# The output projection of a vision tower in 16-bit halves

## The chip, the cores and the metric

The kernel runs on the 8 cores of one Trainium2 chip. Every core does the same work on 4 of the 32 images; the cores do not talk to each other. The time of a run is the device time of its slowest core in microseconds (us). Before the change three runs took 396.58 (median), 396.2 and 398.47 us.

## The reference

The reference makes, for every image, 256 tokens of 256 features out of a state-space kernel (a Vandermonde sum over 64 states, real part), puts a class token in front, and adds two branches: attention over 16 heads of 64, and a small feed-forward layer. Cut to the part that the change touches:

```
q, k, v = heads(xn @ Wq), heads(xn @ Wk), heads(xn @ Wv)      # xn: layer norm of h, (257, 256) an image
q, k = rmsnorm(q) * q_gamma * 8, rmsnorm(k) * k_gamma * 8
attn = softmax(q @ k.T)
out = (attn @ v).reshape(257, 1024) @ Wo                      # Wo: (1024, 256)
h = h + out
h = h + ffn(layernorm(h))
```

## The kernel before

**Preparation.** `preamble_program` builds the token features in four blocks (`side(k)` on VectorE, the powers in `grow` on GpSimd, the products on TensorE, `features_out` on ScalarE) and sends them through device memory, as they have to change partitions. SyncE's queue loads all weights at the start, wo tenth (L318). Beside it the operands' scales are worked out: ScalarE squares wq, wk and wv with a running sum (L382), TensorE adds the sums up over partitions (L445, behind the class token's projections, L421), VectorE reads that (`operand_scales`, L607 to L609), GpSimd takes the power -1/2 (L729, behind its powers of the block before), VectorE keeps the exponents and multiplies (`operand_roots`, L614 to L616) and only then goes on to `side(1)`. ScalarE then writes the 16-bit high halves of the scaled weights and GpSimd the low halves (L736). `ClassDirections` handles what concerns the class token; it also scales wo in place on ScalarE (L202), once its own fp32 product with wo is done.

**Images.** `schedule()` writes an order of slots by hand: 16 slots (one a head) an image, and in each slot each engine takes, in one fixed order, its attention work, then work at the back of earlier images, then work at the front of the next one. Every engine's queue is in order. Scores come two heads at a time from 16-bit halves in three products (`PARTS`: high x high, high x low, low x high), as do the projections of q, k and v and the values. VectorE reads the scores for a row bound (L1580, whose elementwise result is scratch), ScalarE takes the exponentials one slot later (L1448) into one of four fp32 tiles, TensorE turns them two slots after that (L1255), ScalarE copies the high half (L1464) and VectorE the low half (L1595), and TensorE multiplies with v (L1270). GpSimd takes roots (L1200, L1170), scales keys (L1176) and applies the layer norm's affine part (L1189, L1191).

**Back of an image.** VectorE divides by the softmax sums (L1613); four jobs ot0 to ot3 turn the result, two blocks of 128 columns at a time (TensorE L1404, ScalarE's copy L1525, into an fp32 tile `ot` of all 8 blocks), and `project_output` multiplies it with wo in fp32 (L1376): 8 products for each of 2 token tiles and a closing product for the class token (L1378). `WO_PARTS` spreads them: in slots 6 to 9 of the next image 3, 5, 4 and 4 products of the eights; for the last image 8 in slot 1 of the tail, 2 in slot 3, 6 in slot 5. The ot jobs of an image stand in its slots 13 and 14 and in slots 0 and 4 of the next. VectorE then adds the input (L1762, L1763), normalises, and the feed-forward gates follow (ScalarE L1543, VectorE L1796 to L1806).

Of the kernel before, what the change touches and what calls it, by code (L numbers as in the profile page):

```python
# [154 lines left out]
class ClassDirections:  # L155
# [3 lines left out]
    def __init__(self, nc, ctx, psum, wt):  # L159
# [39 lines left out]
    def scalar(self, act):  # L199

        act.wait_ge(self.class_done, 1)
        self.nc.scalar.activation(self.wt.wo[:, :, :], self.wt.wo[:, :, :], ACT.Copy,  # L202
                                  scale=self.wt.unscale[:, 1:2]).then_inc(self.wo_scaled, 1)

    def vector(self, dve):
# [5 lines left out]
        copy(wt.z[:, :], psum[0][0:HEADS, 0:DIM]).then_inc(self.copied, 1)  # L211
# [9 lines left out]
def preamble_program(nc, psum, wt, ins, tokens, cls):  # L221
# [4 lines left out]
    with ctx:  # L226
# [3 lines left out]
        def sem(name):  # L230
# [37 lines left out]
        sums = sb("sums", [P, 4])  # L268
        total = sb("total", [P, 4])
        root = sb("root", [P, 3])  # L270
# [5 lines left out]
            misc[:, lo:hi] for lo, hi in ((P, P + 3 * PAIRS), (160, 160 + 2 * PAIRS), (176, 180), (184, 186), (188, 189)))  # L276
# [58 lines left out]
        def _(act):  # L335
# [43 lines left out]
            for i, (lo, arrived) in enumerate(((QC, wq_in), (KC, wk_in), (VC, wv_in))):  # L379
# [3 lines left out]
                    accum_out=sums[:, (0, 1, 3)[i]:(0, 1, 3)[i] + 1]).then_inc(sums_ready, 1)  # L383
# [18 lines left out]
        def _(pe):  # L402
# [41 lines left out]
            pe.wait_ge(sums_ready, 4)  # L444
# [14 lines left out]
        def _(dve):  # L459
# [144 lines left out]
            def operand_scales():  # L604

                dve.wait_ge(summed, 1)
                link(copy(total[:, :], sum_cols))  # L607
                link(tt(total[:, 1:2], total[:, 1:2], total[:, 3:4], ALU.add))
                ts(total[:, 0:3], total[:, 0:3], 2.0 ** -80, None, ALU.max).then_inc(total_ready, 1)  # L609

            def operand_roots():
# [20 lines left out]
            def class_vectors():  # L632
# [17 lines left out]
                go(copy(wt.value_scale[:, :], root[:, 1:2]))  # L650
# [14 lines left out]
        def _(pool):  # L665
# [55 lines left out]
            for k in range(BLOCKS):  # L721
# [62 lines left out]
EXP_BUFS, RELU_BUFS = 4, 8  # L784
# [122 lines left out]
class ClassRows:  # L907
# [123 lines left out]
def image_program(nc, psum, wt, tokens, cls, out):  # L1031
# [3 lines left out]
    with ctx:  # L1035
# [44 lines left out]
        cp = sb("cp", [HEADS, SEQ])  # L1080
# [5 lines left out]
        scaled = two("scaled", [P, SEQ])  # L1086
# [791 lines left out]
```

## Time and profile before

| | |
|---|---|
| median of 3 runs | 396.58 us |
| the profiled execution, its time | 397.75 us |
| span of its slowest core (core 3) | 396.0 us |
| busy, share of the span | PE 78%, PEld 58%, DVE 74%, ACT 58%, POOL 33% |
| chain that ended last, by engine | PE 37%, DVE 31%, issue 11%, ACT 8%, POOL 8%, DMA 3% |
| projection (L1376) | PE 30.9 us in 128 instructions |

PE is TensorE's matmuls, PEld its weight loads (they run beside matmuls), DVE is VectorE, ACT ScalarE, POOL GpSimd, SP SyncE. An fp32 matmul of the program stands in the trace as two instructions, a 16-bit one as one. Shares are means over preparation, steady state and tail, which have different limits; the chain tells which work was waited for.

### The profile page before, as it was taken

To read this page: it belongs to the slowest core of one execution; us is meant where nothing else is said; L and a number is where in the kernel's file an instruction comes from. 1 tells how busy PE (TensorE), PEld (TensorE's weight loads), DVE (VectorE), ACT (ScalarE), POOL (GpSimd) and SP (SyncE) were. 2 spreads that over 40 slices of the span, in tenths; PEclk is the share of its full clock that TensorE was granted. 3 is DMA by queue.
4 is the path that set the end of the run, shared out by engine and by line. 5 is a ranking of instruction groups with operands and counts; after the bars stand their busy time and mean duration, and the time that the engine had idled before them with its cause. 6 is when DMAs were issued, how large, how long until landed. Compare 5 with 4: busy or idle time off the path is not lost.

```text
span 396.0 us, 9661 instructions; the slowest of 8 cores (389.5 to 396.0 us)
## 1 busy us (share of the span) xinstructions
PE 309.0 (78%) x3670; PEld 230.1 (58%) x3670; DVE 292.8 (74%) x940; ACT 228.4 (58%) x594; POOL 130.8 (33%) x109
## 2 busy tenths in 40 slices
PE   1797233797799689978997987889898989969842
PEld 1896233343556458666675755667676767846521
DVE  3796999134377977898777589978968997966365
ACT  3832540004267676885844589695579896486123
POOL 2699935031607225072033207203321320100010
PEclk9999998598679999999997999999999999998965
DMA  7992221210000000000000000000000000000000
GB/s 198 232 298 103 55 53 42 53 21 0 2 0 2 2 0 2 2 2 2 0 2 1 2 2 2 2 2 2 26 2 2 2 1 2 28 2 2 0 26 27
DMA packets 13205, 11.92 MB, mean 30 GB/s; under 512 B 8916, under 2 KB 11224, under 8 KB 13032
## 3 DMA queue, kind: packets, MB, share of 16 engines
q1 hardware_dynamic: 13160, 11.32, 10.7%
q8 instruction: 29, 0.48, 0.5%
q14 instruction: 16, 0.13, 0.1%
HBM read 9.21 MB, written 2.10 MB: 29 GB/s over the span
## 4 chain that ended last, share of the span: by engine, by line
PE 37%; DVE 31%; issue 11%; ACT 8%; POOL 8%; DMA 3%; SPq 1%; DVEq 0%; POOLq 0%; ACTq 0%
PE bank L1305 9%; DVE i_scaled L1580 4%; PE bank L1255 4%; PE bank L1270 3%; PE bank L1328 3%; PE bank L1319 3%; DVE i_pt L1595 3%; PE bank L1241 3%; DVE t_first L572 3%; PE bank L1376 3%; DVE bank L574 2%; DVE t_cp L581 2%; DVE i_g L1800 2%; ACT i_e L1448 2%; POOL t_series L699 2%
## 5 line engine op out<-in xcount | busy, mean ns | idle before, releaser
L1448 ACT ACTIVATE i_e<-bank,i_nb,i_rq 128x256 f32<-128x256 f32 x128 | 71.4, 570 | 3.1 <-DVE i_scaled L1580 2.9
L1580 DVE TENSOR_SCALAR_CACHE_REDUCE i_scaled<-bank,i_nrq,i_nru 128x256 f32<-128x256 f32 x128 | 64.2, 538 | 2.3 <-PE bank L1241 2.3
L1305 PE MATMUL bank<-k_w,i_xnt 128*128 128x512 f16 x192 | 51.1, 407 | 7.2 <-DVE i_xnt L1670 6.3
L1464 ACT ACTIVATE i_pt<-bank 128x512 f16<-128x512 f32 x64 | 38.7, 605 | 30.2 <-PE bank L1255 30.2
L1595 DVE TENSOR_TENSOR i_pt<-bank,i_pt 128x512 f16<-128x512 f32 x64 | 44.0, 688 | 15.7 <-ACT i_pt L1464 15.2
L1270 PE MATMUL bank<-i_v,i_pt 128*128 128x64 f16 x768 | 33.8, 195 | 21.3 <-DVE i_pt L1595 15.2
L1200 POOL TENSOR_TENSOR i_rk<-i_ss,k_half 128x16 f32<-128x16 f32 x8 | 23.2, 2904 | 80.0 <-DVE i_ss L1730 80.0
L1270 PEld LDWEIGHTS bank<-i_v,i_pt 128*128 128x128 f16 x768 | 27.7, 99 | 36.1 <-DVE i_pt L1595 28.7
L1255 PE MATMUL bank<-k_consts,i_e 128*128 128x128 f32 x256 | 41.0, 283 | 0.0
L1200 POOL TENSOR_TENSOR i_rq<-i_ss,k_half 128x16 f32<-128x16 f32 x8 | 23.3, 2916 | 39.0 <-DVE i_ss L1674 39.0
L434 PE MATMUL bank<-t_series,t_cp 64*32 64x32 f32 x1024 | 15.5, 237 | 25.7 <-DVE t_cp L581 18.4
L1305 PEld LDWEIGHTS bank<-k_w,i_xnt 128*128 128x128 f16 x192 | 18.8, 104 | 27.7 <-ACT i_ce L1512 4.9
L1170 POOL TENSOR_TENSOR i_rstd<-i_mv,k_half 128x2 f32<-128x2 f32 x8 | 5.6, 697 | 83.2 <-DVE i_mv L1710 42.3
L1376 PE MATMUL bank<-k_wo,d_w_t 128*128 128x256 f32 x128 | 30.9, 384 | 0.0
L434 PEld LDWEIGHTS bank<-t_series,t_cp 64*32 64x32 f32 x1024 | 14.5, 151 | 26.6 <-DVE t_cp L581 18.8
L1241 PE MATMUL bank<-i_kt,i_qt 64*128 64x256 f16 x384 | 27.8, 279 | 2.4 <-DVE i_kt L1692 2.0
L1255 PEld LDWEIGHTS bank<-k_consts,i_e 128*128 128x128 f32 x256 | 27.4, 143 | 0.2
L1448 ACT ACTIVATION_READ_ACCUMULATOR i_e<-bank,i_nb,i_rq 128x1 f32 x128 | 26.9, 210 | 0.0
L1319 PE MATMUL bank<-i_xnt,k_w 128*128 128x256 f16 x192 | 24.7, 283 | 1.3 <-DVE i_v L1684 1.3
L1376 PEld LDWEIGHTS bank<-k_wo,d_w_t 128*128 128x128 f32 x128 | 23.1, 190 | 3.8 <-issue 1.3
L421 PE MATMUL bank<-t_xnc,k_w 128*128 128x1 f32 x96 | 20.6, 352 | 4.5 <-DMA k_w<-wq 4.5
L421 PEld LDWEIGHTS bank<-t_xnc,k_w 128*128 128x128 f32 x96 | 20.6, 333 | 4.8 <-issue 4.8
(252 smaller groups left out, 653.1 us busy)
## 6 DMA issues: line engine op xcount, KB each, us to landing
k_w<-wkv SPq DMA_DIRECT2D x2, 1024.0 KB, 15.9
d_w_t<-wqk_t SPq DMA_DIRECT2D x1, 2048.0 KB, 25.9
k_w<-wq SPq DMA_DIRECT2D x1, 1024.0 KB, 9.2
k_wo<-wo SPq DMA_DIRECT2D x1, 1024.0 KB, 27.8
tokens<-turning SPq DMA_DIRECT2D x4, 256.0 KB, 2.3
x_all<-tokens SPq DMA_DIRECT2D x16, 64.0 KB, 4.3
out<-x_all SPq DMA_DIRECT2D x4, 256.0 KB, 2.2
t_ct<-x SPq DMA_DIRECT2D x1, 512.0 KB, 5.9
```

The source lines that it names most:

```text
L421: last = mm(class_cols[:, j:j + 1], wt.w[:, c, j * P:(j + 1) * P], xnc[:, c:c + 1], start=(c == 0), stop=(c == LC - 1))
L1200: pool.tensor_tensor(dst[:, :, heads_of], ss[:, which, :, heads_of], wt.half[:, 0:TT * 8].rearrange("p (t h) -> p t h", t=TT), ALU.pow).th ...
L1241: ins = mm(score_bank(b, h + half)[:, t * SEQ:(t + 1) * SEQ], qt[par][rows, i, pair, t * P:(t + 1) * P], kt[par][rows, j, pair, :], start= ...
L1255: last = tr(bank[:, lo:lo + P], e[h % EXP_BUFS][:, t, k * P:(k + 1) * P], ident[:, :])
L1270: last = mm(psum[4][:, lo:lo + DH], pt[h % 2][:, i, k, t * P:(t + 1) * P], v[b.parity][:, j, k, h * DH:(h + 1) * DH], start=(n == 0), stop ...
L1305: last = mm(bank[:, :], xnt16[:, i, c, t * P:(t + 1) * P], wt.w16[j][:, c, col:col + 512], start=(n == 0), stop=(n == 5))
L1319: last = mm(bank[:, pr * SEQ:(pr + 1) * SEQ], wt.w16[j][:, c, col:col + P], xnt16[:, i, c, :], start=(n == 0), stop=(n == 5))
L1376: mm(dst, ot[:, c, t * P:(t + 1) * P], wt.wo[:, c, :], start=(c == 0), stop=False)
L1448: run(e[h % EXP_BUFS][:, t, :], score_bank(b, h)[:, t * SEQ:(t + 1) * SEQ], ACT.Exp, scale=rq[b.parity][:, t, h:h + 1], bias=nb[:, t, h:h ...
L1464: run(pt[h % 2][:, 0, :, :].rearrange("p k q -> p (k q)"), psum[TURN_BANK][:, :], ACT.Copy).then_inc(s["phi_ready"], 1)
L1580: ts(scaled[t][:, :], score_bank(b, h)[:, t * SEQ:(t + 1) * SEQ], nrq[:, t, h:h + 1], nru[:, t, h:h + 1], ALU.mult, ALU.min, accum_out=nb[ ...
L1595: tt(lo, psum[TURN_BANK][:, :], hi, ALU.subtract).then_inc(s["pt_copied"], 1)
```

## The change

The products with wo are made of 16-bit halves. wo gets a scale of its own, from the same path as the other scales (a fourth column of sums and roots); ScalarE scales it in place and writes the high half, GpSimd writes the low half. Each ot job now copies the bank twice on ScalarE, to fp32 and to the 16-bit high half, and GpSimd writes the low half from both; the fp32 tile keeps two of the four jobs, so the third and fourth job wait for GpSimd's first and second. A product with wo becomes three 16-bit matmuls, which wait for GpSimd's low half. The scale is taken out again where VectorE adds the input. To make room, the exponentials have three tiles, the scores' scratch output is 16-bit, and some small tiles share memory with others that are no longer used.

```diff
@@ ClassDirections
     def scalar(self, act):
         act.wait_ge(self.class_done, 1)
-        self.nc.scalar.activation(self.wt.wo[:, :, :], self.wt.wo[:, :, :], ACT.Copy,
-                                  scale=self.wt.unscale[:, 1:2]).then_inc(self.wo_scaled, 1)
+        run, wt = self.nc.scalar.activation, self.wt
+        run(wt.wo[:, :, :], wt.wo[:, :, :], ACT.Copy, scale=wt.scale[:, 3:4]).then_inc(self.wo_scaled, 1)
+        act.wait_ge(self.wo_scaled, 1)
+        run(wt.wo16[0][:, :, :], wt.wo[:, :, :], ACT.Copy).then_inc(self.wo_scaled, 1)
+
+    def gpsimd(self, pool):
+        pool.wait_ge(self.wo_scaled, 2)
+        pool.tensor_tensor(self.wt.wo16[1][:, :, :], self.wt.wo[:, :, :], self.wt.wo16[0][:, :, :],
+                           ALU.subtract).then_inc(self.wo_low, 1)
...
-        copy(wt.z[:, :], psum[0][0:HEADS, 0:DIM]).then_inc(self.copied, 1)
+        self.nc.vector.tensor_scalar(wt.z[:, :], psum[0][0:HEADS, 0:DIM], wt.out_scale[0:HEADS, 0:1], None,
+                                     ALU.mult).then_inc(self.copied, 1)
@@ preamble_program, ScalarE
+            act.wait_ge(wo_in, 16)
+            run(wt.wo16[1][:, :, :], wt.wo[:, :, :], ACT.Square, accum_out=sums[:, 3:4]).then_inc(sums_ready, 1)
@@ TensorE
-            pe.wait_ge(sums_ready, 4)
+            pe.wait_ge(sums_ready, 5)
             mm(sum_cols, ones[:, :], sums[:, :], start=True, stop=True).then_inc(summed, 1)
@@ VectorE, operand_roots
                 go(ts(wt.scale[:, 0:2], root[:, 0:2], W_RANGE, None, ALU.mult))
+                go(ts(wt.scale[:, 3:4], root[:, 3:4], W_RANGE, None, ALU.mult))
...
-                go(copy(wt.value_scale[:, :], root[:, 1:2]))
+                link(tt(wt.out_scale[:, :], root[:, 1:2], wt.scale[:, 3:4], ALU.mult))
+                go(nc.vector.reciprocal(wt.out_unscale[:, 0:1], wt.out_scale[:, :]))
+                go(nc.vector.reciprocal(wt.out_unscale[:, 1:2], wt.scale[:, 3:4]))
@@ GpSimd
-                    pool.tensor_tensor(root[:, :], total[:, 0:3], wt.half[:, 0:3], ALU.pow).then_inc(root_ready, 1)
+                    pool.tensor_tensor(root[:, :], total[:, 0:4], wt.half[:, 0:4], ALU.pow).then_inc(root_ready, 1)
@@ image_program
-EXP_BUFS, RELU_BUFS = 4, 8
+EXP_BUFS, RELU_BUFS = 3, 8
...
-        scaled = two("scaled", [P, SEQ])
+        scaled = two("scaled", [P, SEQ], F16)
@@ GpSimd, back_work
+                for name in in_slot(BACKS[b.add], slot, "act"):
+                    if name[:2] == "ot":
+                        back.wait_copied(pool, b, name)
+                        j = int(name[2])
+                        cols, kept = slice(2 * j, 2 * j + 2), slice(2 * (j % 2), 2 * (j % 2) + 2)
+                        pool.tensor_tensor(ot16[1][:, cols, :], ot[:, kept, :], ot16[0][:, cols, :],
+                                           ALU.subtract).then_inc(s["ot_low"], 1)
@@ TensorE, project_output
+                pe.wait_ge(cls.wo_low, 1)
...
-                        mm(dst, ot[:, c, t * P:(t + 1) * P], wt.wo[:, c, :], start=(c == 0), stop=False)
+                        for n, (i, j) in enumerate(PARTS):
+                            mm(dst, ot16[i][:, c, t * P:(t + 1) * P], wt.wo16[j][:, c, :], start=(c == 0 and n == 0),
+                               stop=False)
@@ ScalarE, exponentials and back_job
-                    run(e[h % EXP_BUFS][:, t, :], score_bank(b, h)[:, t * SEQ:(t + 1) * SEQ], ACT.Exp,
+                    run(e[(b.add * HEADS + h) % EXP_BUFS][:, t, :], score_bank(b, h)[:, t * SEQ:(t + 1) * SEQ], ACT.Exp,
...
-                ins = run(ot[:, 2 * j:2 * j + 2, :].rearrange("p c t -> p (c t)"), bank[:, :], ACT.Copy)
+                wait(act, s["ot_low"], b, 4, j + 1 - 2)
+                run(ot[:, 2 * (j % 2):2 * (j % 2) + 2, :].rearrange("p c t -> p (c t)"), bank[:, :], ACT.Copy)
+                ins = run(ot16[0][:, 2 * j:2 * j + 2, :].rearrange("p c t -> p (c t)"), bank[:, :], ACT.Copy)
@@ VectorE, back_work
-                    bs.did(tt(h1[:, 0, :], output_bank(b, 0), x[b.add][:, 0, :], ALU.add))
+                    bs.did(stt(h1[:, 0, :], output_bank(b, 0), wt.out_unscale[:, 0:1], x[b.add][:, 0, :],
+                               ALU.mult, ALU.add))
```

## Rows read from the trace of the kernel before

**Rows 1.** Chain of waits, steady state: start us, us, engine, tile, line, instructions.
```profile
148.37 1.31 PE bank L1319 x12
...
190.31 1.30 PE bank L1376 x6
```

**Rows 2.** Timeline, start: start us, us, engine, line, operation, tiles [idle before <-releaser].
```profile
34.56 0.87 POOL L729 TENSOR_TENSOR t_root<-t_total,k_half 128x3 f32<-128x3 f32 x1
...
83.09 0.75 DVE L1566 BATCH_NORM_STATS2 i_bn<-x_all 128x6 f32<-128x256 f32 x2 [12.54 <-DMA x_all<-tokens]
```

**Rows 3.** Timeline of TensorE, the sums over partitions.
```profile
32.36 0.57 PE L445 MATMUL bank<-t_sums,t_ones 128*128 128x4 f32 x2
```

**Rows 4.** Timeline of SyncE's queue; DMA issues, last us to landing: core 3, core 2.
```profile
5.83 0.66 SPq L318 DMA_DIRECT2D k_wo<-wo  x1
...
k_wo<-wo SPq DMA_DIRECT2D x1, 1024.0 KB, 27.8
...
k_wo<-wo SPq DMA_DIRECT2D x1, 1024.0 KB, 23.4
```

**Rows 5.** Timeline of ScalarE, the last of the three squares.
```profile
21.04 1.89 ACT L382 ACTIVATE k_w<-k_w 128x2048 f16<-128x2048 f32 x1
```

**Rows 6.** Timeline of VectorE around the scales.
```profile
33.84 0.17 DVE L609 TENSOR_SCALAR t_total<-t_total 128x3 f32<-128x3 f32 x1
...
36.09 0.56 DVE L615 TENSOR_SCALAR k_scale<-t_root 128x2 f32<-128x2 f32 x1
```

**Rows 7.** Timeline of ScalarE and GpSimd, class stage and first keys.
```profile
88.22 2.00 ACT L202 ACTIVATE k_wo<-k_wo,k_unscale 128x2048 f32<-128x2048 f32 x1 [12.95 <-PE bank L188]
92.88 0.60 ACT L1507 ACTIVATE i_sq<-bank 128x512 f32<-128x512 f32 x1 [2.66 <-PE bank L1305]
...
97.10 2.91 POOL L1200 TENSOR_TENSOR i_rk<-i_ss,k_half 128x16 f32<-128x16 f32 x1 [8.54 <-DVE i_ss L1730]
```

**Rows 8.** Groups by line and form: count, busy us, mean ns, idle before.
```profile
L1692 DVE SCALAR_TENSOR_TENSOR i_kt<-bank,k_gam,i_kt 128x256 f16<-128x256 f32 x32 | 14.0, 477 | 7.3 <-ACT i_kt L1498 7.3
...
L736 POOL TENSOR_TENSOR k_w<-t_scaled_w,k_w 128x2048 f16<-128x2048 f32 x3 | 12.2, 4079 | 0.0
L1684 DVE TENSOR_TENSOR i_v<-bank,i_v 128x512 f16<-128x512 f32 x16 | 11.0, 688 | 13.2 <-ACT i_v L1483 13.1
L1613 DVE TENSOR_TENSOR d_w_t<-bank,i_rinv 128x512 f32<-128x512 f32 x16 | 10.9, 683 | 0.6 <-PE bank L1270 0.6
...
L1525 ACT ACTIVATE d_w_t<-bank 128x512 f32<-128x512 f32 x16 | 9.6, 598 | 6.1 <-PE bank L1404 6.1
```

**Rows 9.** Timeline of TensorE: behind a group of five products; the last image.
```profile
198.08 0.51 PE L1270 MATMUL bank<-i_v,i_pt 128*128 128x64 f16 x12 [1.00 <-DVE d_w_t L1613]
...
363.05 3.62 PE L1376 MATMUL bank<-k_wo,d_w_t 128*128 128x256 f32 x16
```

**Rows 10.** Timeline of ScalarE behind two copies of turned blocks.
```profile
225.25 0.60 ACT L1483 ACTIVATE i_v<-bank 128x512 f16<-128x512 f32 x1 [0.64 <-PE bank L1305]
...
228.46 0.84 ACT L1498 ACTIVATE i_kt<-bank,k_gam 128x256 f16<-128x256 f32 x2
```

**Rows 11.** Timeline of GpSimd and VectorE, the same pair at two places.
```profile
208.88 2.09 POOL L1176 TENSOR_TENSOR i_ks<-i_ks,i_rk 128x512 f32<-128x512 f32 x2
...
209.03 2.09 DVE L1773 TENSOR_SCALAR turning<-turning,i_mv,i_rstd 128x256 f32<-128x256 f32 x2 [0.46 <-POOL x_all L1221]
...
379.93 0.74 DVE L1773 TENSOR_SCALAR turning<-turning,i_mv,i_rstd 128x256 f32<-128x256 f32 x2 [1.46 <-POOL x_all L1221]
```

**Rows 12.** Timeline of the tail, ScalarE, TensorE, VectorE.
```profile
371.04 0.60 ACT L1525 ACTIVATE d_w_t<-bank 128x512 f32<-128x512 f32 x1 [2.92 <-PE bank L1404]
...
371.36 1.99 PE L1376 MATMUL bank<-k_wo,d_w_t 128*128 128x256 f32 x8
...
375.70 0.42 DVE L1762 TENSOR_TENSOR turning<-bank,x_all 128x256 f32<-128x256 f32 x1 [3.96 <-PE bank L1378]
```

**Rows 13.** Spans of the cores.
```profile
core 2: 394.5 us, clock 0.910
```

More of the change, by code:

```diff
@@ L90, in __init__ @@
         self.w16 = [sb(f"w16_{i}", [P, LC, UC], F16) for i in range(2)]
-        self.scale = sb("scale", [P, 3])
+        self.wo16 = [sb(f"wo16_{i}", [P, PAIRS, DIM], F16) for i in range(2)]
+        self.scale = sb("scale", [P, 4])
+        self.out_scale = sb("out_scale", [P, 1])
+        self.out_unscale = sb("out_unscale", [P, 2])
         self.unscale = sb("unscale", [P, 2])
         self.rms_scale = sb("rms_scale", [P, 2])
-        self.value_scale = sb("value_scale", [P, 1])
         self.w = sb("w", [P, LC, WCOLS])
@@ L267, in preamble_program @@
         ones = sb("ones", [P, P])
-        sums = sb("sums", [P, 4])
-        total = sb("total", [P, 4])
-        root = sb("root", [P, 3])
+        sums = sb("sums", [P, 5])
+        total = sb("total", [P, 5])
+        root = sb("root", [P, 4])
         junk = sb("junk", [P, 3 * LC])
@@ L1107, in image_program @@
         relu = [tokens.turning[:, 2 + i // 4, i % 4 * P:(i % 4 + 1) * P] for i in range(RELU_BUFS)]
-        inner = sb("inner", [P, P])
-        g = two("g", [P, P])
+        spare = cls.blocks[:, :, :, :].rearrange("p a c h -> p (a c h)")
+        inner, g = spare[:, 0:P], [spare[:, P:2 * P], spare[:, 2 * P:3 * P]]
         names = ["var_ready", "rstd_ready", "z_ready", "xn_ready", "front_ready",
@@ L1222, in back_work @@
                                        ALU.add).then_inc(s["hb_ready"], 1)
-            images(pool, nothing, front_work, back_work, pre_work, rows=class_rows.gpsimd)
+            images(pool, nothing, front_work, back_work, pre_work, rows=class_rows.gpsimd, directions=cls.gpsimd)
         @block.tensor
@@ L1254, in transpose_probs @@
                         lo = (k * TT + t) * P
-                        last = tr(bank[:, lo:lo + P], e[h % EXP_BUFS][:, t, k * P:(k + 1) * P], ident[:, :])
+                        last = tr(bank[:, lo:lo + P], e[(b.add * HEADS + h) % EXP_BUFS][:, t, k * P:(k + 1) * P], ident[:, :])
                 last.then_inc(s["pt_ready"], 1)
@@ L1369, in project_output @@
                     dst = output_bank(b, t)
-                    need = f"ot{c // 2}" if c < PAIRS else "pt"
+                    need = c // 2 if c < PAIRS else "pt"
                     if need != turned:
-                        back.wait_copied(pe, b, need)
+                        if need == "pt":
+                            back.wait_copied(pe, b, need)
+                        else:
+                            wait(pe, s["ot_low"], b, 4, need + 1)
                         turned = need
                     if c < PAIRS:
-                        mm(dst, ot[:, c, t * P:(t + 1) * P], wt.wo[:, c, :], start=(c == 0), stop=False)
+                        for n, (i, j) in enumerate(PARTS):
+                            mm(dst, ot16[i][:, c, t * P:(t + 1) * P], wt.wo16[j][:, c, :], start=(c == 0 and n == 0),
+                               stop=False)
                     else:
@@ L1761, in back_work @@
                     back.wait_ready(dve, b, "wo")
[L1762 to L1763 removed]
+                    stt = nc.vector.scalar_tensor_tensor
+                    bs.did(stt(h1[:, 0, :], output_bank(b, 0), wt.out_unscale[:, 0:1], x[b.add][:, 0, :],
+                               ALU.mult, ALU.add))
+                    stt(h1[:, 1, :], output_bank(b, 1), wt.out_unscale[:, 0:1], x[b.add][:, 1, :],
+                        ALU.mult, ALU.add).then_inc(s["back_copied_dve"], 1)
                     bs.settle()
```

22 lines of the change are left out of this document (11 added, 11 removed).

## The prediction

> **What bounds the kernel now.** I read the chain of waits first. After image 0's start it hops between TensorE and VectorE, and an instruction there usually starts where the one before it ends; so no single engine is the bound, and a saving counts only where nobody else is late by as much. Two of its rows give the prices of a projection matmul: twelve 16-bit matmuls of 256 columns take 1.31 us and six fp32 ones 1.30 us [rows 1]. An fp32 product is two such instructions in the trace, so it costs 0.433 us; three 16-bit ones cost 0.327 us. Then I read the chain's start, the preparation. There VectorE builds the token features in four blocks, and the first image cannot begin before the last block has gone out and come back: VectorE sits 12.54 us idle until the tokens land at 83.09 [rows 2]. Between the first and the second block VectorE works out the operand scales, with a root from GpSimd in between at 34.56 [rows 2]. Whatever makes these scales late therefore moves the whole rest of the kernel.
>
> **The change, part by part.**
>
> *Preparation, the scale of wo.* ScalarE now also squares wo, and the matmul that adds up the sums waits for it. Today that matmul starts at 32.36, when the class projections leave TensorE [rows 3]. On core 3 the transfer of wo is issued at 5.83 and lands 27.8 us later, so at 33.63; on core 2 it takes 23.4, which by the same issue time is 29.23 [rows 4]. A square of that size is 1.89 us [rows 5]. Core 3: 33.63 + 1.89 = 35.52, plus 0.57 for the sum matmul [rows 3] = 36.09; today it is done at 32.93. VectorE's reading of it ends at 34.01 today, 1.08 later [rows 6], so at 37.17. GpSimd took the root at 34.56, as its own series had kept it busy: 2.61 us later now. The root is one column wider: sixteen columns take 2.91 us [rows 7], so 0.18. The additional scale multiply costs between 0.17 and 0.56 us, as its two neighbours [rows 6]; I take 0.17, since it is not linked to the one ahead of it, and keep 0.56. Sum on core 3: +3.0 us (up to 3.4), all on the path. Core 2's square ends at 31.12, before 32.36: only +0.35. Behind ScalarE's new wait stand the scaled weights, which wait for the scales anyway. No transfer is added or moved.
>
> *Class stage.* ScalarE scales wo in 2.00 us from 88.22 [rows 7] and then writes the high half, another 2.0: to 92.2, and its next work comes at 92.88. GpSimd then subtracts 2048 columns in 4.08 us [rows 8], to 96.3, and its next work, the root for the keys, comes at 97.10 [rows 7]. Nothing, with 0.7 us of cover at each; without the cover the keys of image 0 wait by the excess, at most 4.08. The class row z is scaled instead of copied: nothing. Four small VectorE operations on scales lie in its 12.54 us of idleness.
>
> *Projection on TensorE.* 64 products save 0.106 us each, 6.8 us if all counted. By the kernel's table each of images 0 to 2 has 3, 5, 4 and 4 products in four slots. After the five, TensorE waits 1.00 us for VectorE [rows 9], so their 0.53 us only lengthens that wait. The others stand in unbroken TensorE work with VectorE waiting for them: 11 x 0.106 x 3 = 3.5 us. In the last image sixteen instructions (8 products) run from 363.05 for 3.62 us [rows 9], with the next values behind them: 0.85. Gain: 4.3 us; ends 0 and 6.8.
>
> *Copies on ScalarE.* Sixteen more of 0.60 us [rows 8]. Most fall in front of idle time, as the first of an image, behind which ScalarE idles 0.64 us until a v job [rows 10]. The second one of an image is different: the scaled keys follow it at once at 228.46 [rows 10], and VectorE needs them. One exposed copy an image: 3 x 0.60 = +1.8; ends 0 and 15 x 0.60 = 9.0. The PSUM bank is held 0.6 us longer; the next job on it comes a slot or more later.
>
> *Low halves on GpSimd.* A quarter of 4.08, 1.02 us each, sixteen times. In a slot they stand ahead of the root for the queries, which then waits for ScalarE's copies; it is used two slots or more later. Their other effect is on VectorE. A pair of tensor_scalar on SBUF data takes 2.09 us while GpSimd scales keys, against 0.74 for the same pair elsewhere [rows 11]: 1.35 us lost per meeting. I take one such meeting on the path, +1.3: the last low half of an image comes in the slot in which VectorE splits the next image's input with such an operation. The ends are 0 and seventeen meetings.
>
> *VectorE.* The residual add becomes a scalar_tensor_tensor: 0.48 instead of 0.42 us from PSUM [rows 8, 12], twice in each of four images, +0.4. The scores' scratch output becomes 16-bit; 16-bit and fp32 results out of PSUM take 688 and 683 ns [rows 8], so nothing, either way within 128 x 0.005 us.
>
> *Three exponential buffers.* Exponentials of head h now need the transposes of head h-3. On ScalarE the copy of these same transposes stands ahead of them in program order already, so the wait is implied: nothing. The tiles that now share memory have no new wait either.
>
> *Tail.* The last turned pair reaches ScalarE at 371.04. Two copies end at 372.24, GpSimd ends at 373.26. Today twelve fp32 instructions and two closings run from 371.36 to 375.70 [rows 12]: 12 x 0.217 = 2.60 and 1.74 for the closings. After: 373.26 + 12 x 0.109 + 1.74 = 376.31, +0.6. The ends are 0 and +1.2, if the low half takes as long as 1.02 and 0.6 more.
>
> *Sum for core 3:* 3.0 - 4.3 + 1.8 + 1.3 + 0.4 + 0.6 = +2.8 on the profiled 397.75 (a span of 396.0 and 1.75 around it). That execution is 1.17 above the median of 396.58. On a core like core 2 the sum is +0.2, and core 2 is only 1.5 us shorter [rows 13]; the time is that of the slowest core, so I take +2.4 on the median: **399.0 us**.
>
> **Rivals.**
>
> *Faster: the landing does not decide.* If on the cores that end last wo lands in time, 0.35 replaces 3.0. With the gain of 4.3 and losses between none and the 4.1 taken above, the time is 392.6 to 396.7; with all 6.8 of gain it would be 390.1. For it: core 2's landing. Against it: the core that ended last is one with the late landing. Chance 0.28, of which 0.13 lies below 392.6.
>
> *Slower: GpSimd holds VectorE up.* The place is SBUF during the sixteen low halves; the price is 1.35 us per meeting [rows 11]; it decides from the third meeting on the path, at 399.0 + 2 x 1.35 = 401.7, and with six it is 405.8. For it: the one meeting in the trace held both instructions. Against it: what VectorE does most, the scores and the splits into halves, takes one operand from PSUM. Chance 0.16.
> The Trainium skill, GPSIMD Engine Reference, section Key points, says that GpSimd shares its SBUF interfaces with VectorE and contends with VectorE instructions in a two-port mode or with two SBUF inputs; by that rule the gates' accumulations, which have two SBUF inputs, would be held as well, and the case would be the likely one. The trace agrees for the pair in rows 11.
>
> *The gain stays inside.* If TensorE's shorter projection only lengthens its waits for VectorE, as after the group of five [rows 9], the 4.3 is lost: 399.0 + 4.3 = 403.3. This is also the case in which the change does not do what it says, the 16-bit products not being shorter in place. For it: the interleaving of the engines; against it: the twelve 16-bit matmuls with loads of their own in rows 1. Chance 0.11.
>
> **How the numbers follow.** The forecast has a chance of 0.45 and its own range 397.0 to 401.0, by the two kinds of core and the terms' nearer ends. What a measurement can tell from no change is 1%, 4.0 us: 392.6 and 400.5. Faster: 0.13 of the first rival. Slower: 0.16 and 0.10 of the other two, and 0.07 of the forecast's upper end: 0.33. The rest, 0.54, is within 1%. The range leaves out one in ten below and one in ten above: 393.5 to 403.5.
>
> **What would show it.** In the changed profile: the sum matmul starting 3 us later on a core with wo landing past 31 us, and the tokens' landing moved alike; projection groups of 9, 15 and 12 instructions at 0.109 us; ScalarE's second copies with idle time behind three of four; VectorE's tensor_scalar times beside GpSimd's sixteen subtractions; TensorE idle for some 1 us before the last products. The prediction is wrong if the scales come no later, if GpSimd's low halves hold VectorE many times, or if another stage moves by more than a microsecond.

## The result, and the profile of the changed kernel

The changed kernel takes 403.98 us (402.56 to 406.07 in four runs) against 396.86 us of the kernel before in the same job: ratio 1.0177, 95% interval [1.0123, 1.0232]. I had said 399.0 us and a range that ended at 403.5, so the change is slower by more than I allowed for. Some executions are in a slower state; ratios leave these out, and as the profiled execution of wo_early (below) is one of them, its falls are not counted.

The profiled execution took 403.86 us. The first view is the list of the cores: span, and mean granted clock of TensorE.

```profile
core 0: 394.5 us, clock 0.910
...
core 3: 402.0 us, clock 0.908
core 4: 397.6 us, clock 0.898
...
core 6: 393.7 us, clock 0.917
```

Over the eight cores the mean span rose from 393.0 to 395.8 us, by 2.8; the longest rose from 396.0 to 402.0. That the mean rise equals my sum for core 3 is luck: on the mean of the cores the images start 0.5 us earlier, where the sum had 3.0 later, and two falls of TensorE's clock that the sum did not have, described below, add 1.8 and 1.0. So I compared stage by stage and core by core. As a ruler I took the start of each of ScalarE's 64 copies of turned exponentials (line 1495; line 1464 before), sixteen an image, counted 0 to 15. A *step* is the time from one copy to the next and has the number of the copy that it leads to. On core 3 the images changed by +0.9, -2.2, +2.3 and +4.4 us and the tail by +0.7. On core 0 image 3 changed by +0.5 only. The kernel before is not free of low clock either: from 212 to 220 us its core 3 has 0.52 and 0.63 in two stretches of 4 us, the changed kernel's 0.58 and 1.00, and most of the -2.2 is that (1.3 us at step 9 of image 1).

**Image 3, the place where core 3 loses most.** The next fence is ScalarE's timeline on core 3 (start us, us, engine, line, operation, tiles, count). The second copy stands ahead of the exponentials:

```profile
340.73 0.60 ACT L1557 ACTIVATE d_w_t<-bank 128x512 f32<-128x512 f32 x1 [2.20 <-PE bank L1435]
341.22 0.59 ACT L1558 ACTIVATE d_w_t<-bank 128x512 f16<-128x512 f32 x1
341.70 0.57 ACT L1479 ACTIVATE i_e<-bank,i_nb,i_rq 128x256 f32<-128x256 f32 x1
```

TensorE's timeline at the same place, with the idle time and its releaser in brackets:

```profile
343.33 0.83 PE L1266 MATMUL bank<-i_kt,i_qt 64*128 64x256 f16 x12
344.94 0.72 PE L1295 MATMUL bank<-i_v,i_pt 128*128 128x64 f16 x12 [0.78 <-DVE d_w_t L1646]
345.47 1.09 PE L1280 MATMUL bank<-k_consts,i_e 128*128 128x128 f32 x4
```

The values matmuls waited 0.78 us for VectorE. Four transposes of exponentials then took 1.09 us, and in the kernel before 0.64. That kernel's wait at this place is shorter by the exponentials' delay:

```profile
344.15 0.51 PE L1270 MATMUL bank<-i_v,i_pt 128*128 128x64 f16 x12 [0.29 <-DVE d_w_t L1613]
344.49 0.64 PE L1255 MATMUL bank<-k_consts,i_e 128*128 128x128 f32 x4
```

The view of windows shows why the transposes slowed: for each stretch its length, the busy time of PE, weight loads, DVE, ACT and POOL, and then TensorE's granted clock (1.00 is 2.4 GHz, 0.50 is 1.2; a value between is the mean of a stretch that holds both). Changed kernel, core 3:

```profile
337.00:343.00 6.00, 6.00 (x82) 5.37 (x82) 5.36 (x21) 2.87 (x8) 3.04 (x3) 1.00 0.13 45
343.00:345.00 2.00, 1.22 (x19) 0.75 (x18) 1.58 (x4) 1.58 (x6) 0.05 (x1) 1.00 0.00 0
345.00:349.00 4.00, 4.00 (x42) 3.61 (x44) 2.93 (x10) 0.60 (x1) 0.00 (x0) 0.51 0.02 4
349.00:355.00 6.00, 6.00 (x54) 4.76 (x53) 0.76 (x2) 2.50 (x8) 0.00 (x0) 0.50 0.00 0
355.00:361.00 6.00, 3.67 (x39) 2.80 (x36) 4.69 (x17) 6.00 (x18) 1.16 (x1) 0.50 0.00 0
361.00:367.00 6.00, 6.00 (x33) 2.63 (x32) 5.01 (x18) 5.77 (x18) 0.00 (x0) 0.62 0.01 4
367.00:372.00 5.00, 5.00 (x53) 3.75 (x52) 2.38 (x7) 1.42 (x3) 1.15 (x1) 1.00 0.00 0
```

Behind the wait the clock is at 1.2 GHz for some 20 us (16 us in full, then about three quarters of a stretch of 6). The kernel before is at 1.00 there until 354 and then at 0.72 in one stretch of 6 us. The steps 9, 10 and 11 of image 3 are longer by 0.65, 1.66 and 2.08 us on core 3, and by as much on core 4; on the other six by 0.0, 0.0 and 0.48. Core 0 has the same wait (0.79 us, at 341.24) and keeps its clock behind it:

```profile
341.00:347.00 6.00, 5.76 (x90) 4.98 (x92) 4.00 (x13) 2.60 (x8) 0.00 (x0) 1.00 0.01 3
```

I call this the *fall in image 3*. What decides between two cores with the same wait, no row shows. There is a sign of the fall in the three executions of the change that were not profiled: their longest cores have a mean clock of 0.882 to 0.887. In short_second_copy, pool_high, last_first_pair_short and class_row_fill (below), whose profiles show no such fall, no core of any run behind the ratio is under 0.89.

**Image 2.** Behind the group of five products (now fifteen 16-bit matmuls) TensorE on core 3 waits for the exponentials and then for VectorE:

```profile
263.01 0.27 PE L1406 MATMUL bank<-k_wo,i_ot_low 128*128 128x256 f16 x1
264.22 0.83 PE L1266 MATMUL bank<-i_kt,i_qt 64*128 64x256 f16 x12 [0.93 <-ACT i_e L1479]
266.11 0.51 PE L1295 MATMUL bank<-i_v,i_pt 128*128 128x64 f16 x12 [1.05 <-DVE d_w_t L1646]
266.46 1.02 PE L1280 MATMUL bank<-k_consts,i_e 128*128 128x128 f32 x4
```

The kernel before:

```profile
265.86 0.83 PE L1241 MATMUL bank<-i_kt,i_qt 64*128 64x256 f16 x12 [0.43 <-ACT i_e L1448]
267.75 0.51 PE L1270 MATMUL bank<-i_v,i_pt 128*128 128x64 f16 x12 [1.06 <-DVE d_w_t L1613]
```

The shorter projection has gone into the first wait, the one for ScalarE (0.43 to 0.93). I had said that it would lengthen the second, the one for VectorE [rows 9], and that one stays. The windows of the changed kernel show what I had not said at all:

```profile
261.00:265.00 4.00, 3.07 (x38) 2.42 (x33) 3.54 (x14) 4.00 (x13) 0.00 (x0) 1.00 0.00 0
265.00:269.00 4.00, 2.94 (x23) 1.82 (x22) 3.86 (x16) 2.87 (x9) 2.10 (x1) 0.69 0.00 0
269.00:273.00 4.00, 4.00 (x29) 3.25 (x28) 2.40 (x10) 1.32 (x5) 0.84 (x1) 0.50 0.02 4
273.00:277.00 4.00, 4.00 (x44) 2.97 (x43) 2.47 (x8) 1.74 (x6) 0.00 (x0) 0.95 0.00 0
```

The kernel before has 1.00 in all four stretches. Steps 5 and 6 are longer by 0.4 to 0.7 and by 1.6 to 1.8 us on six of eight cores, by nothing on cores 6 and 7: the *fall in image 2*, 2.1 to 2.4 us. (Core 7 loses 1.8 us at step 9 instead.)

**Preparation.** TensorE, ScalarE and GpSimd on core 2, where wo landed late:

```profile
32.98 1.91 ACT L396 ACTIVATE k_wo<-k_wo 128x2048 f16<-128x2048 f32 x1 [10.13 <-DMA k_wo<-wo]
35.04 0.59 PE L458 MATMUL bank<-t_sums,t_ones 128*128 128x5 f32 x2 [2.38 <-ACT k_wo L396]
36.38 1.03 POOL L745 TENSOR_TENSOR t_root<-t_total,k_half 128x4 f32<-128x4 f32 x1 [1.93 <-DVE t_total L622]
```

The delay that I forecast exists, but on core 3, the longest, wo landed early this time: the same square began at 29.43, the sum matmul at 32.18 without a wait, the root at 34.26 (34.56 before, rows 2). Over the eight cores the root starts between 33.8 and 36.4. In other runs with the same preparation the longest cores are late ones: in the profile of class_row_fill (below) the root starts at 37.6 to 38.6 on cores 1, 2 and 6, the tokens come at 84.5 to 85.6 there and at 80.5 to 82.5 on the others, and these three cores are the longest. In short_second_copy the longest core has its root at 38.1.

**Tail**, core 3, against rows 12:

```profile
376.88 0.59 ACT L1558 ACTIVATE d_w_t<-bank 128x512 f16<-128x512 f32 x1
377.55 1.15 POOL L1240 TENSOR_TENSOR i_ot_low<-d_w_t 128x512 f16<-128x512 f32 x1 [4.95 <-ACT d_w_t L1558]
378.75 0.39 PE L1406 MATMUL bank<-k_wo,d_w_t 128*128 128x256 f16 x2 [1.21 <-POOL i_ot_low L1240]
381.63 0.48 DVE L1796 SCALAR_TENSOR_TENSOR turning<-bank,k_out_unscale,x_all 128x256 f32<-128x256 f32 x1 [4.55 <-PE bank L1409]
```

From the last copy of exponentials to the end it is 29.14 us on the mean of the cores, 28.43 before: +0.7.

**GpSimd and VectorE**, groups by line (count, busy us, mean ns, idle before), changed kernel and then kernel before:

```profile
L1836 DVE SCALAR_TENSOR_TENSOR d_blocks<-turning,k_cols,d_blocks 128x128 f32<-128x128 f32 x56 | 18.8, 364 | 0.1
L1240 POOL TENSOR_TENSOR i_ot_low<-d_w_t 128x512 f16<-128x512 f32 x16 | 18.5, 1157 | 96.9 <-ACT d_w_t L1558 96.9
...
L1832 DVE TENSOR_SCALAR d_blocks<-turning,k_cols 128x128 f32<-128x128 f32 x4 | 1.9, 483 | 3.7 <-ACT turning L1576 3.7
```

```profile
L1800 DVE SCALAR_TENSOR_TENSOR i_g<-turning,k_cols,i_g 128x128 f32<-128x128 f32 x56 | 18.3, 352 | 0.2
L1796 DVE TENSOR_SCALAR i_g<-turning,k_cols 128x128 f32<-128x128 f32 x4 | 1.4, 342 | 1.6 <-ACT turning L1543 1.6
```

The gates' accumulations and their first operations lose 0.5 us each in all, and each loss is one meeting with a low half. A first operation takes 0.91 us beside one, the other three 0.34 to 0.35; an accumulation near 319.6 us takes 0.98, where 0.35 is usual:

```profile
355.63 1.16 POOL L1240 TENSOR_TENSOR i_ot_low<-d_w_t 128x512 f16<-128x512 f32 x1 [12.58 <-ACT d_w_t L1558]
355.96 0.91 DVE L1832 TENSOR_SCALAR d_blocks<-turning,k_cols 128x128 f32<-128x128 f32 x1 [3.24 <-ACT turning L1576]
```

So a meeting costs 0.56 or 0.63 us here, not 1.35, and among these 60 operations there are two. The Trainium skill, GPSIMD Engine Reference, section Key points, says that GpSimd shares its SBUF interfaces with VectorE and contends with instructions in a two-port mode or with two SBUF inputs. These rows agree with that in sign; the price is about a microsecond of VectorE's time in the whole kernel.

### The profile page after: what moved, and what is told of

Read it like the earlier page. It is cut to its first block, busy times and chain, and to the rows that moved or that the text cites. A ratio compares the mean times of both kernels' runs of the same rounds, so it can differ in the third digit from the quotient of the medians.

```text
span 402.0 us, 9854 instructions; the slowest of 8 cores (392.4 to 402.0 us)
## 1 busy us (share of the span) xinstructions
PE 309.6 (77%) x3734; PEld 230.6 (57%) x3734; DVE 295.0 (73%) x943; ACT 239.4 (60%) x613; POOL 153.5 (38%) x126
## 4 chain that ended last, share of the span: by engine, by line
PE 38%; DVE 30%; issue 10%; ACT 9%; POOL 8%; DMA 3%; SPq 1%; DVEq 0%; POOLq 0%; ACTq 0%
PE bank L1330 8%; PE bank L1280 4%; DVE i_scaled L1613 4%; PE bank L1295 4%; PE bank L1353 3%; PE bank L1344 3%; PE bank L1266 3%; PE bank L1406 3%; DVE i_pt L1628 3%; DVE t_first L585 3%; DVE bank L587 2%; DVE t_cp L594 2%; DVE d_blocks L1836 2%; ACT i_e L1479 2%; POOL t_series L715 2%
## 5 line engine op out<-in xcount | busy, mean ns | idle before, releaser
L1613 DVE TENSOR_SCALAR_CACHE_REDUCE i_scaled<-bank,i_nrq,i_nru 128x256 f16<-128x256 f32 x128 | 64.3, 540 | 1.5 <-PE bank L1266 1.4
L1330 PE MATMUL bank<-k_w,i_xnt 128*128 128x512 f16 x192 | 52.0, 413 | 7.3 <-DVE i_xnt L1703 5.0
L1240 POOL TENSOR_TENSOR i_ot_low<-d_w_t 128x512 f16<-128x512 f32 x16 | 18.5, 1157 | 96.9 <-ACT d_w_t L1558 96.9
L1295 PE MATMUL bank<-i_v,i_pt 128*128 128x64 f16 x768 | 35.1, 198 | 21.5 <-DVE i_pt L1628 15.2
L1295 PEld LDWEIGHTS bank<-i_v,i_pt 128*128 128x128 f16 x768 | 28.7, 101 | 36.7 <-DVE i_pt L1628 28.1
L1280 PE MATMUL bank<-k_consts,i_e 128*128 128x128 f32 x256 | 43.3, 295 | 0.0
L1330 PEld LDWEIGHTS bank<-k_w,i_xnt 128*128 128x128 f16 x192 | 19.0, 105 | 28.2 <-issue 5.8
L1266 PE MATMUL bank<-i_kt,i_qt 64*128 64x256 f16 x384 | 28.4, 284 | 3.1 <-DVE i_kt L1725 2.0
L1280 PEld LDWEIGHTS bank<-k_consts,i_e 128*128 128x128 f32 x256 | 29.0, 149 | 0.2
L1406 PE MATMUL bank<-k_wo,d_w_t 128*128 128x256 f16 x128 | 23.4, 285 | 1.2 <-POOL i_ot_low L1240 1.2
L1266 PEld LDWEIGHTS bank<-i_kt,i_qt 64*128 64x128 f16 x384 | 17.1, 98 | 12.2 <-issue 4.7
```

What stands on the lines that cost most here:

```text
L1266: ins = mm(score_bank(b, h + half)[:, t * SEQ:(t + 1) * SEQ], qt[par][rows, i, pair, t * P:(t + 1) * P], kt[par][rows, j, pair, :], start= ...
L1280: last = tr(bank[:, lo:lo + P], e[(b.add * HEADS + h) % EXP_BUFS][:, t, k * P:(k + 1) * P], ident[:, :])
L1295: last = mm(psum[4][:, lo:lo + DH], pt[h % 2][:, i, k, t * P:(t + 1) * P], v[b.parity][:, j, k, h * DH:(h + 1) * DH], start=(n == 0), stop ...
L1330: last = mm(bank[:, :], xnt16[:, i, c, t * P:(t + 1) * P], wt.w16[j][:, c, col:col + 512], start=(n == 0), stop=(n == 5))
L1406: mm(dst, ot16[i][:, c, t * P:(t + 1) * P], wt.wo16[j][:, c, :], start=(c == 0 and n == 0), stop=False)
L1613: ts(scaled[t][:, :], score_bank(b, h)[:, t * SEQ:(t + 1) * SEQ], nrq[:, t, h:h + 1], nru[:, t, h:h + 1], ALU.mult, ALU.min, accum_out=nb[ ...
```

## The experiments

Theory 1: the clock falls at new waits of TensorE, in image 2 behind the shorter projection, in image 3 behind ScalarE's second copy. Theory 2: the scales come late. Theory 3: ScalarE's copies or GpSimd's low halves cost this much by themselves. Times of one job are against that job's own kernel before (398.2, 399.4 and 398.8 us in the three jobs), so the ratios are what to compare. The changed kernel was measured in four runs of a job of its own, so a difference between its ratio and another carries some 2.5 us either way. The table counts the cores with each fall in the profiled execution, and gives image 3's median length over the cores (copy 0 to copy 15).

| kernel | ratio, 95% | fall in image 2 | fall in image 3 | image 3, us |
|---|---|---|---|---|
| before | 1 | 0 | 0 | 54.2 |
| changed | 1.0177 [1.0123, 1.0232] | 6 | 2 | 54.7 |
| four_products | 1.0178 [1.0143, 1.0212] | 0 | 5, and 2 in part | 60.3 |
| before_narrow | 0.9932 [0.9910, 0.9955] | 4 | 0 | 52.5 |
| wo_early | 1.0132 [1.0089, 1.0175] | not counted | not counted | not counted |
| short_second_copy | 0.9998 [0.9974, 1.0023] | 7 | 0 | 52.5 |
| fill_slot7 | 1.0104 [1.0073, 1.0135] | 0 | 2 | 53.8 |
| pool_high | 0.9992 [0.9965, 1.0018] | 3 | 0 | 52.9 |
| last_first_pair_short | 1.0019 [1.0002, 1.0036] | 4 | 0 | 53.3 |
| before_second_copy | 1.0055 [1.0017, 1.0093] | 0 | 0 | 55.4 |
| class_row_fill | 1.0056 [1.0024, 1.0088] | 7 | 0 | 54.8 |
| halves_last_image | 0.9976 [0.9944, 1.0008] | 0 | 0 | 53.5 |
| short_low | 1.0100 [1.0066, 1.0133] | 7 | 4 | 56.1 |
| before_three_buffers | 1.0000 [0.9971, 1.0029] | 0 | 0 | 54.0 |

**four_products.** The product of the two low halves is added.

```diff
-for n, (i, j) in enumerate(PARTS):
+for n, (i, j) in enumerate(PARTS + ((1, 1),)):
```

> The changed kernel with a fourth 16-bit product (low half by low half) in every group of the output projection, so that TensorE's projection is about as long as the fp32 one (64 products x 0.11 us more, of which some 4.3 us stood on the path by my own sum). Theory 1, the clock: what the shorter projection saves is given back because TensorE then waits longer for VectorE behind the groups and its granted clock falls to 1.2 GHz in places where it stayed at 2.4 before; with the longer projection those falls go away in image 2 (0.67 to 0.50 becomes 1.00 between 263 and 273 us on core 3) and the time stays at 401 to 405 in spite of the added work. Theory 2, the weights' scales come late, and theory 3, ScalarE's second copies and GpSimd's low halves: the clock is a by-product, the added work comes on top, 407 to 409.

As long a projection as in fp32, and not slower than the change: the time theory 1 gave. That the two ratios agree to a ten-thousandth is chance, as image 2 is 1.6 us shorter on the median and image 3 is 5.6 us longer. The fall in image 2 is gone on all cores, and the wait ahead of it is back at 0.40 (core 0):

```profile
262.99 0.83 PE L1266 MATMUL bank<-i_kt,i_qt 64*128 64x256 f16 x12 [0.40 <-ACT i_e L1479]
...
342.61 0.77 PE L1295 MATMUL bank<-i_v,i_pt 128*128 128x64 f16 x12 [0.78 <-DVE d_w_t L1646]
```

The second line is the wait of image 3, unchanged, and there the clock fell on more cores than in the change. A longer projection therefore doesn't help image 3; that fall has another cause.

**before_narrow.**

```diff
-mm(dst, ot[:, c, ...], wt.wo[:, c, :], ...)
+n = DIM if c == 0 else 184
+mm(dst[:, 0:n], ot[:, c, ...], wt.wo[:, c, 0:n], ...)
```

> The kernel before with its fp32 products of pairs 1 to 7 cut to 184 of 256 columns (pair 0 whole), so that TensorE's projection takes three quarters of its time as in the change, and nothing else of the change is there; part of the projection is left out. Theory 1, the clock: the saving is taken back where TensorE then waits for VectorE, and its clock falls behind the groups of five products: 395 to 398, no faster than before. Theories 2 and 3 (scales, copies, low halves eat the saving): without them the whole saving of my sum shows, 392 to 393.

This kernel leaves out 72 of 256 columns of the products of seven of eight pairs. It is 2.7 us faster (0.0068 x 398): more than theory 1 said, less than the whole 4.3. The shorter projection alone, with no copies, no scales and no GpSimd, makes TensorE's wait 1.03 us and brings the fall in image 2 on four of eight cores:

```profile
260.92 0.83 PE L1241 MATMUL bank<-i_kt,i_qt 64*128 64x256 f16 x12 [1.03 <-ACT i_e L1449]
```

**wo_early.** The line that issues wo's transfer is moved up by two transfers.

> The changed kernel with the transfer of the output weights issued ahead of the row vectors and of the transposed query and key weights, so that it lands some microseconds sooner. Theory 2, late scales: the cores whose transfer landed at 26 us start the images up to 2 us sooner, and if one of them is the slowest the time falls to 401 to 402.5. Theory 1: the slowest core was not held there, 403 to 405.

The root now starts at 33.7 to 34.5 us on all cores, where it was 33.8 to 36.4 in the change. The ratio is lower by 0.0045, and the two intervals overlap. On the 396.86 of the kernel before it gives 402.1 us, which is in the range of theory 2, with an interval that reaches into that of theory 1 (400.4 to 403.8). With no late scales the kernel is still 3.5 to 6.9 us slower than before, so they are not what made the change slow; whether they add nothing or some us, this run doesn't settle.

**short_second_copy.**

```diff
-run(ot16[0][...], bank[:, :], ACT.Copy)
+n = 2 * SEQ if b.add == 0 else 32
+run(ot16[0][...][:, 0:n], bank[:, 0:n], ACT.Copy)
```

> The changed kernel whose ScalarE copies only 32 of 512 columns of the high halves in images 1 to 3 (image 0 whole; the other columns keep image 0's values), so that the second copy costs some 0.4 us less each time. Theory 1: six exposed steps of 0.48 go, and with the late copy of the last image's first pair goes the wait in the class rows behind which the clock fell on two cores (4.4 us there): 397 to 400. Theory 3 with ScalarE's copies as the whole cause: 400 to 401, clock rows unchanged. Theory 2: 402 to 404, as only the preparation matters.

The whole slowdown goes, 7.1 us by the ratios, though the copies' own exposed time in images 1 to 3 is 1.65 us (0.10 + 0.19 + 1.36, from the steps below) and 0.43 in the tail. No core has the fall in image 3; seven still have the one in image 2, and the time is that of the kernel before. TensorE's wait in image 3 is down to 0.38 us. So image 3 sets the loss.

**last_first_pair_short.** The same for one copy in sixteen, that of the first two pairs of the last image.

> The changed kernel whose ScalarE copies only 32 of 512 columns of the high halves for the first two pairs of the last image; all other second copies are whole. Theory: this one copy (0.48 us at the eighth step of the last image) starts the fall of the clock that costs 4.4 us on some cores: image 3 at 54.2 on all cores, none at 58.6, and the time 399 to 400.5. Rival, any of the copies in the last image starts it, or it is the sum of all copies: a third or more of the cores keep 58, time 402 to 404.

Ratio 1.0019: one copy of 0.59 us was worth 6.3 us, give or take 2.3; the fall and the copy's own 0.48 together are 4.4 by the steps. On core 1 TensorE waits half as long (its timeline), and the clock stays:

```profile
346.56 0.51 PE L1295 MATMUL bank<-i_v,i_pt 128*128 128x64 f16 x12 [0.38 <-DVE d_w_t L1647]
```

The windows of the same core:

```profile
345.00:351.00 6.00, 5.62 (x88) 4.56 (x86) 4.51 (x13) 3.42 (x13) 0.00 (x0) 1.00 0.01 3
```

**class_row_fill.** The copy stays; TensorE is only given something to do in the wait.

```diff
 scores(b, slot)
+if b.add == BATCHES - 1 and slot == 12:
+    for n in range(7):
+        mm(psum[5][:, 32:DIM], wt.wo16[0][:, n, 0:P], wt.wo16[0][:, n, 32:DIM], start=True, stop=True)
```

> The changed kernel, second copies whole, with seven 16-bit matmuls of 224 columns (0.09 us each, results not used) put in front of the wait of the last image's class rows in which TensorE stood 0.78 us for VectorE before its clock fell. Theory, the wait itself brings the fall: no core shows the 4.4 us between the ninth and eleventh step, image 3 at 53.7 to 54.7 on all cores, the copy's own 0.48 stays; 399 to 400.5. Rival, the fall comes from something else about the late copy: image 3 at 58 to 59 on a quarter or more of the cores, 402 to 405.

Timeline of core 1; line 1305 is the filler:

```profile
345.84 0.83 PE L1266 MATMUL bank<-i_kt,i_qt 64*128 64x256 f16 x12
346.60 0.84 PE L1305 MATMUL bank<-k_wo 128*128 128x224 f16 x7
347.46 0.51 PE L1295 MATMUL bank<-i_v,i_pt 128*128 128x64 f16 x12
```

Its windows:

```profile
345.50:351.50 6.00, 5.99 (x89) 4.76 (x87) 4.51 (x13) 3.42 (x12) 0.07 (x1) 1.00 0.01 3
```

The values start as late as before, since VectorE is as late, but there is no idle time ahead of them, and no core has the fall; image 3 is 53.7 to 54.9 on all eight. Work whose result is thrown away made the kernel 4.8 us faster by the ratios, give or take 2.5. That is the strongest of the runs for theory 1: nothing else was touched. Chance on single cores doesn't explain it: in the profiles of the changed kernel, four_products, fill_slot7 and short_low, where every core has the idle 0.78 us, the clock fell on 13 of 32 cores (and later on 2 more); in those of short_second_copy, pool_high, last_first_pair_short and this one, where it is 0.4 us or less or filled, on none of 32.

**fill_slot7.**

```diff
+for n, (i, j) in enumerate(PARTS + ((1, 1),) * (slot == 7)):
```

> The changed kernel with the fourth 16-bit product only in the group of five products of images 0 to 2 (15 more matmuls of 0.11 us in all, 0.55 us in each of three images). Theory 1, the clock falls behind the shortened projection in image 2: that fall (2.4 us between the fifth and seventh step of image 2, seen on 5 of 8 cores of the changed kernel and 7 of 8 of the one with short second copies) goes on most cores, images 0 and 1 stay within 0.6; image 2 from 68.3 to about 66.5 to 67, time 402 to 403 as the last image keeps its own fall on some cores. Rival, TensorE's length there does not matter to the clock: image 2 stays at 68.3 or grows to 68.8.

The fall in image 2 is gone on all cores (first wait 0.41 on core 3). But six cores lose 1.8 us or more at step 9 of the same image against the kernel before, where one core of the change did; image 2, from its copy 0 to that of image 3, is 67.6 on the median, 0.7 less than in the change, not 1.5. Two cores keep the fall in image 3. (The change has the fall in image 2 on six cores, not on the five that I wrote.)

**before_second_copy.**

```diff
-EXP_BUFS, RELU_BUFS = 4, 8
+EXP_BUFS, RELU_BUFS = 3, 8
...
+again = sb("again", [P, 2 * SEQ], F16)
...
-ins = run(ot[...], bank[:, :], ACT.Copy)
+run(ot[...], bank[:, :], ACT.Copy)
+ins = run(again[:, :], bank[:, :], ACT.Copy)
```

> The kernel before with three buffers for exponentials and with ScalarE's second copy added, into a scratch tensor that nothing reads; fp32 projection, no GpSimd work, no scales. Theory: the copy alone, with TensorE's work unchanged, costs 0.5 us at six steps and starts the fall of the last image's clock on some cores: 400 to 405, image 3 at 55.5 to 60. Rival, copies and shorter projection only together disturb TensorE: 398 to 399.5, no image 3 above 56.

The copies alone cost their exposed time, 2.2 us by the ratio, and no core has the fall, although TensorE stands the same 0.78 us (core 0):

```profile
343.28 0.51 PE L1271 MATMUL bank<-i_v,i_pt 128*128 128x64 f16 x12 [0.78 <-DVE d_w_t L1615]
```

So the wait makes the fall possible and doesn't force it. The runs behind its ratio spread from 398.7 to 403.5 us, and only one was profiled. No core of them has a mean clock under 0.894, the kernel before none under 0.893, so they show no sign of the fall; whether one had it stays open.

**pool_high.** GpSimd makes the high halves too, from the fp32 copy.

```diff
+if not (b.add == BATCHES - 1 and j == 3):
+    pool.tensor_copy(ot16[0][:, cols, :], ot[:, kept, :]).then_inc(s["ot_high"], 1)
+    wait(pool, s["ot_high"], b, 4, j + 1)
 pool.tensor_tensor(ot16[1][:, cols, :], ...)
...
-ins = run(ot16[0][...], bank[:, :], ACT.Copy)
+if b.add == BATCHES - 1 and j == 3:
+    ins = run(ot16[0][...], bank[:, :], ACT.Copy)
```

> The changed kernel with the high halves made by GpSimd from the fp32 copy in place of ScalarE's second copy, except for the last pairs of the last image. Theory: ScalarE's second copies in the last image (a late exponential, a wait of TensorE and the fall of its clock, 0.5 or 4.4 us by core) are what made the change slow: 0.5 us goes at each of six steps and the fall of the last image on all cores, 397 to 398.5, image 3 at 52.5 to 53.7 on every core. Rival, GpSimd holds VectorE up at their shared port: GpSimd's work at these places doubles (16 x about 1 us more) and the time stays at 401 to 405.

```profile
L1243 POOL TENSOR_TENSOR i_ot_low<-d_w_t 128x512 f16<-128x512 f32 x16 | 18.5, 1158 | 6.1 <-ACT d_w_t L1562 4.9
L1241 POOL CAST d_w_t<-d_w_t 128x512 f16<-128x512 f32 x15 | 9.3, 617 | 78.9 <-ACT d_w_t L1560 78.9
```

GpSimd's conversion takes 617 ns, ScalarE's took 606, and GpSimd has the time: 7.3 us back by the ratios, give or take 2.4, with half as much GpSimd work again. TensorE's wait in image 3 is 0.30 us, as before the change. The rival, that GpSimd holds VectorE up, falls with this run.

**short_low.**

```diff
+n = SEQ if b.add == 0 else 16
+pool.tensor_tensor(ot16[1][:, cols, 0:n], ot[:, kept, 0:n], ot16[0][:, cols, 0:n], ...)
```

> The changed kernel whose GpSimd makes only 16 of 256 columns of the low halves per pair in images 1 to 3 (image 0 whole), so that GpSimd's 1.16 us each time becomes some 0.2. Theory, GpSimd costs next to nothing but at the end (1 us of the last pair's low half, on the path there): 402 to 403.5, image 3 with falls as in the change. Rival, GpSimd holds VectorE up at many places: 398 to 400, image 3 at 53 to 54 on all cores.

Between the two expectations by time (1.0100), and with theory 1's by place: the tail is 0.9 us shorter (28.2 against 29.1), image 1 as in the change, image 2 0.35 shorter, and four cores have the fall in image 3. The two long gate operations are gone as well (the first operations take 344 ns on the mean). GpSimd's price is about 1.3 us, most of it in the tail.

**before_three_buffers.**

> The kernel before with three buffers for exponentials, their order carried over the images; nothing else. Both theories: as before, ratio 0.998 to 1.002; a part of the slowdown would show as 1.003 or more.

Nothing, as forecast.

**halves_last_image.** The version that the runs pointed to: fp32 in images 0 to 2, 16-bit halves (both by GpSimd) for six pairs of the last image.

```diff
+halves = final and c < PAIRS - 2
...
+if c < PAIRS and not halves:
+    mm(dst, whole[:, c % 4 if final else c, ...], wt.wo[:, c, :], ...)
...
```

> 16-bit halves in the last image alone, and there only for pairs 0 to 5, both halves made by GpSimd; pairs 6 and 7 of the last image and images 0 to 2 in fp32 as before; preparation as in the change. Theory: images 0 to 2 as before (no second copies, no shorter projection, so no new falls of the clock), image 3 at 52.5 to 53 in place of 54.2, the end as before (28.4): 395 to 396 against 396.9, ratio 0.995 to 0.998. Rival, the preparation (later scales) holds the slowest core: 397.5 to 399.

Image 3 is 53.5 in place of 54.2 and the tail 28.3 in place of 28.4; no fall of the two kinds. Whether the later scales take part of the gain, as the rival says, stays open: in the profiled execution the longest core has the latest root (36.8), but core 2 with 36.7 is one of the shorter ones, and the same version with wo's transfer issued early was not run. The ratio is where I put it, but its interval reaches 1, so I don't call it faster than the kernel before.

## Why the prediction was wrong, step by step

- **Preparation, +3.0 on core 3.** The mechanism is there on the cores where wo lands late (root at 36.38 on core 2). Where wo lands changes from execution to execution, and on core 3 the images start 0.1 us earlier this time (118.5 at copy 0, 118.7 before). I had taken one execution's landing for a property of the core. The rival "the landing does not decide" fits the profiled execution; in class_row_fill and short_second_copy, where the fall in image 3 is gone, the longest cores are those where wo lands late.
- **Projection, -4.3.** Mis-sized. The steps on all cores show -0.31, -0.23 and -0.42 for the projection of image 0, -0.31 and -0.42 for image 1, -0.50 and -0.42 for image 2, and -0.84 in the last image: -3.5 in all. The 16-bit prices were right (0.327 us a product). Of the group of five, which I had given nothing, 0.23 came out in image 1, and in image 2 its saving went into a wait for ScalarE.
- **Second copies, +1.8.** By their own exposed time near: +0.48 at step 13 of image 0, +0.10 and +0.19 net in image 2, +0.40, +0.48 and +0.48 in image 3, together 2.1. But I let each copy cost only itself.
- **GpSimd and VectorE, +1.3.** Too high: 0.35 in image 2, by short_low.
- **Residual +0.4 and tail +0.6.** The residual's operations take 484 and 476 ns in place of 425 and 415, and the tail is +0.7.
- **The step that failed** has no line in my sum: I priced a longer wait of TensorE at nothing, in two of its terms. In the projection's, the saving of the group of five "only lengthens that wait". In the copies', "One exposed copy an image: 3 x 0.60" has each cost its own length at most, although the copy delays an exponential, that delays VectorE, and TensorE waits 0.78 us for VectorE instead of 0.29. Behind such a wait the granted clock can be at 1.2 GHz for the next 7 us (image 2) or 20 us (image 3). Core 3 has both: +2.1 at steps 5 and 6 of image 2 and +3.9 at steps 9 to 11 of image 3 (0.65 + 1.66 + 2.08, less the copy's own 0.48), and 1.0 more at steps 13 and 14. The second decides the time, and it came by the copies. The terms above, without the tail and the residual, come to about -1.0 (-3.5 + 2.1 + 0.35); from the first copy to the last, cores 6 and 7, which have neither fall, changed by -0.7 and +0.7, and core 7's 1.8 at step 9 of image 2 is in that.
- **The rivals.** "The gain stays inside" named 403.3 us and is near the measured time by luck: before_narrow shows that 2.7 us of the gain do come out when the copies aren't there. "GpSimd holds VectorE up" is refuted by pool_high.
- **The slowest core.** A fall of 3.9 us that two of eight cores have is a loss of 1.0 us on the mean and of all of it on the time. I had treated eight cores as two kinds, not as eight draws.

The Trainium skill, TensorE: Matmul & The Clock Gate, section What's actually happening, says that this clock is gated to one of two rates, by what the engine did just before. The windows agree: stretches at 1.00 and at 0.50, and the lower one begins behind waits, though not behind each of them.

## What to carry to other kernels

Before a change shortens an engine's work or delays its input, look in the windows at TensorE's granted clock behind each wait that would grow, and put a price on the stretch of half speed that may follow, not on the wait alone. Look at all cores: on eight of them a loss that comes by chance on one or two is the loss of the kernel, and where a transfer lands on a core in one execution is no property of that core. Where a wait can't be removed, a few matmuls with a discarded result in it may be cheaper than the wait.

## What the runs showed of the hardware that I had not expected

- A copy of 0.59 us on ScalarE, 0.48 of it exposed, cost some 6.3 us of kernel time, by way of TensorE's clock (last_first_pair_short); seven matmuls of 0.84 us together bought some 4.8 us of it back (class_row_fill).
- Two cores of one execution with the same program and the same 0.78 us wait differ in whether the clock falls; so do kernels with the same wait (four_products 5 to 7 cores, before_second_copy none of 8). Why stays open.
- Removing one fall can move it: fill_slot7 lost it at step 5 of image 2 and had one at step 9 on six cores; in pool_high the five cores without the first lose 1.8 us there.
- A VectorE operation beside one of GpSimd's low halves took 0.91 us instead of 0.35, another 0.98 instead of 0.35 (changed kernel, core 3); with the low halves cut short both are gone (short_low).
